# Attention over paged keys on one core: value products of four key heads in one group, and loops of two stages written out

### Which function is being tuned?

```python
q, k, v = x @ Wq.T, x @ Wk.T, x @ Wv.T          # 32 query heads, 8 key heads, 128 wide
q, k = rope(rmsnorm(q), pos), rope(rmsnorm(k), pos)
k_all = concat(k_cache[block_table], k)         # 16 pages of 32 cached keys, then 32 new ones
v_all = concat(v_cache[block_table], v)
scores = q @ k_all.T * SCALE, cached keys from cache_seqlens on masked out
o = softmax(scores) @ v_all                     # each key head serves 4 query heads
x = x + o @ Wo.T
...                                             # then a gated MLP with adapters and two adapter layers
```

### What does the change do?

In the attention, the probabilities of the new keys are no longer transposed unit by unit: ScalarE copies them (`copy_new`) side by side for four units, and one transpose of 128 columns serves the four (`transpose_new`). The new values lie in four row blocks to match, which four small loads fill. The value products of a unit come four units behind its transposes and stand in front of the transposes of their step; the four outputs of a group fill one PSUM bank, and one copy of 512 columns takes them out (`out`). Outputs are stored by halves of four heads. The new keys are kept once instead of twice, so a head's keys take 544 columns instead of 576. The passes over pairs in projection and attention are written out one after the other on all engines but SyncE, whose attention loop stays. In the projection, the key tables are built inside the second pass, and the row numbers after the last. SyncE reads four page numbers at a time. Shortened:

```diff
-        def pairs(eng, body, later=lambda: None):
-            body(0, True, 0)
-            later()
-            with eng.Fori(1, PAIRS_Q) as it:
-                body(it, False, 0)
-            body(PAIRS_Q, False, 1)
+        def pairs(eng, body):
+            for it in range(PAIRS):
+                body(it, it == 0, it // PAIRS_Q)
...
+                        if it == 1 and j in KEY_TABLES:
+                            last = table_part(1, 1.0, KEY_TABLES[j])
+                            if KEY_TABLES[j] == 3:
+                                then(last)
...
+        GROUP = 4
         PROBS = 4
+        MIX_LAG = 4
         kg, q = kv["k"], kv["q"]
         vg = [kv["v0"], sb("v_pages1", [P, KCH, HK * D])]
         vn, pn = kv["vn"], kv["pn"]
-        mask = [sb(f"mask{n}", [P, KEYS]) for n in range(2)]
+        mask = sb("mask", [P, KEYS])
...
+        pnew = [sb(f"probs_new{n}", [P, GROUP, SEQ]) for n in range(2)]
...
-        pt = [sb(f"probs_t{n}", [P, KCH, P]) for n in range(2)]
-        o = [sb(f"o_t{n}", [P, HK, P]) for n in range(2)]
+        pt = [sb(f"probs_t{n}", [P, KCH, P]) for n in range(MIX_LAG)]
+        o = [sb(f"o_t{n}", [P, GROUP, P]) for n in range(2)]
...
+        def mix_bank(g, r=None):
+            at = (6 + g % 2) * BANK
+            return ps[:, at:at + BANK] if r is None else ps[:, at + r * P:at + r * P + P]
+        CHUNK = [c // CPH * WIDE + KHALF + c % CPH * P for c in range(KCH)]
         def pairs(eng, body, last=False):
-            body(0, True, False)
-            with eng.Fori(1, PAIRS - last) as it:
-                body(it, False, False)
-            if last:
-                body(PAIRS - 1, False, True)
+            for it in range(PAIRS):
+                body(it, it == 0, last and it == PAIRS - 1)
...
+                def load_v_new(b, n):
+                    by_head = lambda v: v.rearrange("s (g r d) -> s g r d", g=HALVES, r=GROUP)
+                    for r in range(GROUP):
+                        sp.dma_start(by_head(vn[n][r * SEQ:r * SEQ + SEQ, :])[:, :, r, :],
+                                     by_head(s["v"][bass.ds(b * SEQ, SEQ), :])[:, :, r, :]).then_inc(vn_in[n], 16)
...
+                def values(b, n):
+                    if late(b, 3):
+                        sp.wait_ge(pv_done, (b - 2) * HK)
+                    load_v_new(b - 1, 1 - n)
+                def step(b, n):
+                    if late(b, 2):
+                        sp.wait_ge(k_lo_done, (b - 1) * HK)
+                        sp.wait_ge(q_lo_done, (b - 1) * HK)
+                    load_new(sp, s, kv, b, n)
+                    if late(b, 3):
+                        store(b - 3, 0)
+                    pages(b, n, 0, 4)
+                    if late(b, 3):
+                        store(b - 3, 1)
+                    values(b, n)
+                    pages(b, n, 4, 4)
+                    pages(b, n, 8, 4)
...
-                        nc.tensor.transpose(ps[:, (4 + b) * BANK + c * P:(4 + b) * BANK + c * P + P],
-                                            src[:, CHUNK[c]:CHUNK[c] + P], ident)
-                    wait(pe, o_done, u - 1)
-                    nc.tensor.transpose(ps[0:SEQ, (6 + b) * BANK:(6 + b) * BANK + P], src[:, NEW:NEW + SEQ], ident)\
-                      .then_inc(pt_done, 1)
+                        last = nc.tensor.transpose(ps[:, (4 + b) * BANK + c * P:(4 + b) * BANK + c * P + P],
+                                                   src[:, CHUNK[c]:CHUNK[c] + P], ident)
+                    last.then_inc(pt_done, 1)
+                def transpose_new(it, j):
+                    g = j // GROUP
+                    pe.wait_ge(pnew_done, it * UNITS + j + 1)
+                    wait(pe, o_done, it * GROUPS + g - 1)
+                    nc.tensor.transpose(mix_bank(g, 0), pnew[g % 2][:, :, :].rearrange("p r k -> p (r k)"), ident)\
+                      .then_inc(pn_done, 1)
                 def mix(it, j):
-                    u, n, h, b = it * UNITS + j, j // HK, j % HK, j % 2
+                    u, n, h = it * UNITS + j, j // HK, j % HK
+                    g, r = j // GROUP, j % GROUP
                     if h == 0:
                         pe.wait_ge(v_in[n], (it + 1) * 16 * KCH)
-                        pe.wait_ge(vn_in[n], (it + 1) * 16)
+                        pe.wait_ge(vn_in[n], (it + 1) * 16 * GROUP)
+                    if r == 0:
+                        pe.wait_ge(pn_out, it * GROUPS + g + 1)
                     pe.wait_ge(pt_out, u + 1)
-                    dst = ps[:, (6 + b) * BANK + P:(6 + b) * BANK + 2 * P]
+                    dst, cols = mix_bank(g, r), slice(h * D, h * D + D)
                     for c in range(KCH):
-                        nc.tensor.matmul(dst, vg[n][:, c, h * D:h * D + D], pt[b][:, c, :], start=(c == 0), stop=False)
-                    nc.tensor.matmul(dst, vn[n][:, h * D:h * D + D], pn[b][:, :], start=False, stop=True)\
-                      .then_inc(pv_done, 1)
+                        nc.tensor.matmul(dst, vg[n][:, c, cols], pt[r][:, c, :], start=(c == 0), stop=False)
+                    nc.tensor.matmul(dst, vn[n][:, cols], pn[g % 2][:, :], start=False, stop=True).then_inc(pv_done, 1)
                 def body(it, first, last):
                     for j in range(UNITS):
+                        if j >= MIX_LAG:
+                            mix(it, j - MIX_LAG)
+                        elif not first:
+                            mix(it - 1, j - MIX_LAG + UNITS)
                         transposes(it, j)
-                        if j >= 1:
-                            mix(it, j - 1)
-                        elif not first:
-                            mix(it - 1, UNITS - 1)
+                        if j % GROUP == GROUP - 1:
+                            transpose_new(it, j)
                         ahead(scores, it, j, AHEAD, last)
                 for j in range(AHEAD):
                     scores(0, j)
                 pairs(pe, body, last=True)
-                mix(PAIRS - 1, UNITS - 1)
+                for j in range(UNITS - MIX_LAG, UNITS):
+                    mix(PAIRS - 1, j)
...
-                    wait(act, pv_done, u - 1)
-                    nc.scalar.activation(pt[b][:, :, :].rearrange("p c x -> p (c x)"), bank(ps, 4 + b), ACT.Copy)
-                    nc.scalar.activation(pn[b][0:SEQ, :], ps[0:SEQ, (6 + b) * BANK:(6 + b) * BANK + P], ACT.Copy)\
+                    if j % GROUP == GROUP - 1:
+                        g = j // GROUP
+                        act.wait_ge(pn_done, it * GROUPS + g + 1)
+                        wait(act, pv_done, (it * GROUPS + g - 1) * GROUP)
+                        nc.scalar.activation(pn[g % 2][:, :], mix_bank(g, 0), ACT.Copy).then_inc(pn_out, 1)
+                    wait(act, pv_done, u + 1 - MIX_LAG)
+                    nc.scalar.activation(pt[j % MIX_LAG][:, :, :].rearrange("p c x -> p (c x)"), bank(ps, 4 + b), ACT.Copy)\
                       .then_inc(pt_out, 1)
+                def copy_new(it, j):
+                    act.wait_ge(prob_done, it * UNITS + j + 1)
+                    if j % GROUP == 0:
+                        wait(act, pn_done, it * GROUPS + j // GROUP - 1)
+                    src = pr[j % PROBS][:, :].rearrange("p (g x) -> p g x", g=2)[:, :, 0:KHALF]
+                    nc.scalar.activation(pnew[j // GROUP % 2][:, j % GROUP, :].rearrange("p (g x) -> p g x", g=2), src,
+                                         ACT.Copy).then_inc(pnew_done, 1)
                 def body(it, first, last):
                     for j in range(UNITS):
...
                             copy_out(it, j - 2)
                         elif not first:
                             copy_out(it - 1, j - 2 + UNITS)
+                        if j >= 1:
+                            copy_new(it, j - 1)
+                        elif not first:
+                            copy_new(it - 1, UNITS - 1)
...
-                def out(it, j):
-                    u, n, h = it * UNITS + j, j // HK, j % HK
-                    dve.wait_ge(pv_done, u + 1)
-                    if h == 0:
-                        wait(dve, o_st[n], it * 16)
-                    at = (6 + j % 2) * BANK + P
-                    nc.vector.tensor_copy(o[n][:, h, :], ps[:, at:at + P]).then_inc(o_done, 1)
+                def out(it, g):
+                    dve.wait_ge(pv_done, (it * GROUPS + g + 1) * GROUP)
+                    wait(dve, o_st[g % 2], (it * 2 + g // 2) * 16)
+                    nc.vector.tensor_copy(o[g % 2][:, :, :].rearrange("p r x -> p (r x)"), mix_bank(g)).then_inc(o_done, 1)
...
-                        if at(OUT_LAG):
-                            out(*at(OUT_LAG))
+                        if at(OUT_LAG) and (j - OUT_LAG) % GROUP == GROUP - 1:
+                            out(at(OUT_LAG)[0], at(OUT_LAG)[1] // GROUP)
                         ahead(rest_k, it, j, K_REST, last)
                         if at(1):
                             inverse(*at(1))
                         if j % HK == 0:
```

(114 more changed lines are left out.)

23 lines of the change are left out of this document (11 added, 12 removed).

### What did one profiled run look like?

The page is one execution under the profiler, slowest core; times in us unless marked ns, Lnnn a source line. Parts: engine busy times, 40 slices in busy tenths (PEclk is TensorE's granted clock), DMA queues, the critical chain, the costliest instruction groups (busy, mean ns, idle before and its releaser), DMA issues. The chain is left out here.

```text
span 1467.4 us, 32046 instructions
## 1 busy us (share of the span) xinstructions
PE 1410.2 (96%) x9304; PEld 1255.5 (86%) x9304; DVE 1029.0 (70%) x2344; ACT 911.0 (62%) x2166; POOL 833.8 (57%) x1127
## 2 busy tenths in 40 slices
PE   5999999999999999999999999989999989999999
PEld 3878888878999999999999999987888867877787
DVE  8989999708999999989999998966233223344324
ACT  5878888737888888878888887865224033232321
POOL 6646566547787787777878777727100055463500
PEclk8999999999999999999999999999999999999999
DMA  5222325287898889888888987948440053264311
GB/s 170 87 87 115 143 86 199 79 304 238 278 298 280 270 267 288 289 267 270 271 286 286 297 276 243 285 182 326 187 161 12 0 201 116 70 196 133 116 51 58
DMA packets 194528, 284.96 MB, mean 194 GB/s; under 512 B 17441, under 2 KB 153377, under 8 KB 188962
## 3 DMA queue, kind: packets, MB, share of 16 engines
q1 hardware_dynamic: 163490, 184.27, 38.4%
q0 software_dynamic: 30976, 99.90, 20.2%
HBM read 240.06 MB, written 44.04 MB: 194 GB/s over the span
## 5 line engine op out<-in xcount | busy, mean ns | idle before, releaser
L850 PE MATMUL ps<-probs_t,v_pages 128*128 128x128 f32 x2048 | 273.3, 277 | 4.8 <-DMA v_pages<-in_v_rows,v_rows_now 2.9
L901 ACT ACTIVATE probs<-probs,low 128x544 f32<-128x544 f32 x256 | 192.1, 750 | 112.2 <-DVE low L945 110.0
L850 PEld LDWEIGHTS ps<-probs_t,v_pages 128*128 128x128 f32 x2048 | 251.3, 193 | 8.8 <-DMA v_pages<-in_v_rows,v_rows_now 3.1
L938 DVE TENSOR_TENSOR k_lo<-k_pages,k_hi 128x576 fp32r<-128x576 f32 x256 | 198.5, 776 | 43.9 <-ACT k_hi L878 43.9
L121 PE MATMUL ps<-k_hi,q_lo 128*128 128x272 f32 x512 | 172.1, 336 | 16.2 <-DVE k_lo L938 7.8
L945 DVE CUSTOM_DVE_ANT_0 probs<-ps,mask 128x544 f32<-128x544 f32 x256 | 182.9, 714 | 0.0
L932 DVE TENSOR_SCALAR probs<-probs,inv 128x544 f32<-128x544 f32 x256 | 149.2, 583 | 38.4 <-PE ps L123 4.8
L878 ACT ACTIVATE k_hi<-k_pages 128x576 fp32r<-128x576 f32 x256 | 170.6, 667 | 4.8 <-DMA k_pages<-in_k_pages 3.9
L121 PE MATMUL ps<-w_qkv_hi,x_lo 128*128 128x512 f32 x384 | 160.3, 417 | 9.7 <-POOL w_qkv_lo L606 8.3
L223 POOL DMA_INDIRECT v_pages<-in_v_rows,v_rows_now x128 | 130.4, 1018 | 58.5 <-issue 31.6
L210 POOL DMA_INDIRECT k_pages<-in_k_pages,k_rows_now x128 | 130.4, 1019 | 55.2 <-issue 29.3
(11 more groups left out here) (158 smaller groups left out, 3260.6 us busy)
## 6 DMA issues: line engine op xcount, KB each, us to landing
k_pages<-in_k_pages SPq DMA_DIRECT2D x384, 128.0 KB
q_scratch<-k_pages SPq DMA_DIRECT2D x8, 2048.0 KB, 7.3
q<-q_scratch SPq DMA_DIRECT2D x32, 512.0 KB
o_scratch<-o_t SPq DMA_DIRECT2D x32, 512.0 KB
o_in<-o_scratch SPq DMA_DIRECT2D x16, 1024.0 KB, 8.8
w_qkv<-in_w_qkv SPq DMA_DIRECT2D x11, 1024.0 KB, 8.9
w_gu<-in_w_gu SPq DMA_DIRECT2D x22, 512.0 KB, 4.1
k_pages<-k_scratch SPq DMA_DIRECT2D x64, 128.0 KB
```

Source lines behind the costliest of these rows:

```text
L850: nc.tensor.matmul(dst, vg[n][:, c, h * D:h * D + D], pt[b][:, c, :], start=(c == 0), stop=False)
L901: nc.scalar.activation(p[:, :], p[:, :], ACT.Exp, bias=low[b][:, 0:1], scale=-1.0, accum_out=tot[b][:, :]).then_inc(exp_done, 1)
L938: nc.vector.tensor_tensor(k_lo[j % RING][:, :, :], kg[n][:, :, h, :], k_hi[j % RING][:, :, :], ALU.subtract)\
```

### What were the times without the change?

| what | value |
|---|---|
| time, median of 3 runs | 1468.07 us (1467.19 to 1468.63) |
| profiled execution, its own time | 1469.24 us |
| its span in the trace | 1467.4 us |
| mean granted TensorE clock, share of full speed | 0.986 |
| TensorE matmul busy | 1410.2 us (96%) |
| VectorE busy | 1029.0 us (70%) |
| ScalarE busy | 911.0 us (62%) |
| GpSimd busy | 833.8 us (57%) |
| data moved by DMA | 284.96 MB, mean 194 GB/s |

### What was predicted before the run?

TensorE was taken as the bound, with a circle through VectorE close behind. TensorE-bound (gain 27 us, loss 3) gave 1444 us, circle-bound (gain 8, loss 3) about 1463; the likeliest lay between, 1456, range 1438 to 1471.

### What happened to the run time?

Slower: a run takes 4.8% more time than it did.

The changed kernel takes 1536.57 us (median of four runs, 1535.01 to 1538.5) against 1468.35 us of the kernel before, a ratio of 1.048 with a 95% interval from 1.046 to 1.0499. It is slower by 68 us. The forecast was 1456 us.

The account below looks back on a forecast made before the run.

Parts of the forecast that it names:

- TensorE looks like the bound: In the attention, TensorE was taken to start a head's transposes every 2.43 us without idling, 2.50 us on average.
- The matmuls that the change takes out: Transposes of the new keys' probabilities on TensorE: 192 fewer at 0.11 us each were to give 21 us.
- the forecast saving of TensorE: TensorE alone was to gain 27 us, to 1441 us: 21 from fewer transposes and 6 from written-out loops.
- The circle over VectorE: Attention's exponential, reciprocal, normalisation and mask: 2.39 us a head, rising to 2.47 with the wide output copy; gain 8 us.
- The loss of 3 us at the end of the stage: At the attention's end, the last four value products wait for the last group's transposes: about 3 us lost.
- Written-out loops: Writing loops out was to give back TensorE's idle 0.46 us at some 14 loop turns, 6 us in all.
- strongest way: The wide copy costs 0.5 us more in the VectorE circle, not 0.3; circle 2.52 us, kernel slower at 1476 us.

### Why was the prediction wrong?

The main cause: in the attention GpSimd was the bound, not TensorE, and the change gave GpSimd waits that it had not had. GpSimd splits the queries and gathers pages in one queue, in order. In the kernel before this queue was full for 19.87 us of a sequence of 20.15 us, and every wait of TensorE between 400 and 960 us ended about 0.1 us behind one of GpSimd's subtractions; two added subtractions a sequence, 0.53 us each, made the kernel before 48 us slower. After the change GpSimd waited 42.6 us for key pages between 400 and 960 us, where it had not waited for them before, and a sequence took 22.32 us. With eight of twelve page loads left out, these waits went and the changed kernel took 1493.6 us in place of 1536.6; with all pages loaded, but four loads of new values moved behind them, it took 1508.2 us. With the eight loads left out and GpSimd's copies of row numbers taken out as well it took 1460.2 us.

Point by point:

- "TensorE looks like the bound" is the step that failed. It rested on TensorE's steps of 2.43 us without idle time; GpSimd, busy for 79% of the same stretch where TensorE was busy for 98%, does not occur in the forecast. GpSimd's 79% was a full queue: gaps of 0.30 us between two gathers and 0.81 us behind each copy of row numbers belong to its work. TensorE was close behind, as eight steps of 2.43 us are 19.44 us of the sequence's 20.15 us. The Trainium skill, in "Perfetto Trace Analysis", section "Identifying the Most-Contended Engine", takes the busy percentage as the measure of GpSimd's load. Here the measurements differ from that, since the engine at 79% was the one that bound, and they decide.
- The matmuls that the change takes out were sized right and were worth nothing. 192 transposes went (9304 matmuls before, 9112 after), and in the changed kernel a step of TensorE fell from 2.43 to 2.31 us, or 2.51 us with the group's transpose, as forecast. The time went into waiting: 2.97 us at a stretch for GpSimd's split behind the value gather. A second wait was in no term of the forecast either: the value product behind a group's transpose needs ScalarE's copy of its result. With eight page loads left out and GpSimd's copies of row numbers taken out, TensorE waited for that copy (0.49 us at 520.04), a step with the group's transpose took 3.04 to 3.17 us, and a head 2.50 us on average, as in the kernel before. So even with GpSimd relieved the forecast saving of TensorE did not show in its pace.
- The circle over VectorE (exponential, reciprocal, normalisation, mask) was to lengthen from 2.39 to 2.47 us a head. The wide copy holds VectorE for 0.60 us, as estimated, but the sum was wrong: it added 0.3 us on every fourth head and did not take the copy of 0.28 us off the other three. Turns of 2.33 us, and of 2.62 us with the copy, make 2.40 us. In the changed kernel TensorE's waits were not for this circle.
- The loss of 3 us at the end of the stage came: from the last score product to the output projection it is 11.65 us before and 14.34 us after.
- Written-out loops were to give 6 us, 0.46 us of idle time at each loop's turn. That idle time was a wait for GpSimd: TensorE started at 681.55, 0.10 us behind the end of a subtraction of GpSimd. With the attention's loops put back, the changed kernel took 1531.8 us, 5 us less: there they gave nothing. The projection, also written out, ends 3.8 us earlier (the first scores start at 325.30 us, before at 329.11 us); this was not tried alone.
- The forecast had no term for what the change moved on GpSimd and SyncE, and that decided the time. The value product stands four units further back, so the value buffers come free later, and the value gather went from behind the eighth query split of a sequence to behind the fourth. Before, GpSimd gathered values while the next pages landed; now it meets the next sequence's pages with nothing else to do, and the gather delays the last four splits and the scores, on which the release of the key buffers hangs. On SyncE, stores and four loads of new values stand between the pages. With only these four loads moved behind the pages, GpSimd's waits for pages fell to 3.5 us, and the kernel took 1508.2 us.
- The "strongest way" to end slower, a wide copy of more than 0.6 us, was not the one that came, and its 1476 us is 60 us short.

Other trials set limits to this account. Taking SyncE's wait for the query splits from the front of its loads gained nothing (1537.6 us), because the key buffers came free no earlier. Putting the stores behind the pages too made it 1765.2 us, because output copies then waited for stores. The value gather's new place, tried alone in the kernel before, gave 1718.9 us, but by values that came too late (207.1 us of TensorE's waits), which the changed kernel avoids by its lag. So how the 68 us divide between the gather's new place and SyncE's new order is not settled. The rows put the larger growth at the gather: the stretch from GpSimd's first to its last split of a sequence went from 13.97 to 19.67 us, while the stretch from SyncE's load of queries to the issue of the last page went from 16.4 to 17.4 us. Taking the pages' lateness away gave 28 us back with all bytes loaded and 43 us without eight of the pages; shortening GpSimd's own work gave 33 us on top of the 43.

### What carries over to other kernels?

Before a saving is booked, look at the timeline of every in-order queue over one turn of the pipeline, start to start, and add up its work: a queue without a free stretch may be the bound, whatever its busy share, and it is when the others' waits end right behind its instructions. A deeper lag between two stages holds buffers longer, so ask which loads wait for these buffers, in which queue they stand, and what stands behind them there.

### What did the runs show of the hardware?

GpSimd's busy time is well under the time that it holds its queue: gathers with spans of 0.94 us start 1.25 us apart (525.13, then 526.38 in the kernel before). The Trainium skill, in "Perfetto Trace Analysis", section "GPSIMD Engine Instruction", advises timing GpSimd's instructions by the spacing of their starts; the trace agrees.

Its rounding copy of 128 columns took 0.29 us, or 0.80 us where VectorE's subtraction of keys ran (in the changed kernel GpSimd's copy from 517.17 to 517.97, VectorE's subtraction from 517.11 to 517.82). Between 420 and 620 us of the changed kernel the 22 such copies that ran beside a subtraction of keys took 0.70 us on average, the 50 others 0.37 us. With eight page loads left out and the copies of row numbers taken out, GpSimd's pairs of copy and subtraction took up to 1.26 us each (533.68 to 534.94); this may be why taking these copies out gave less than their length, but no run tried it alone. The Trainium skill, in "SBUF — State Buffer", section "SBUF: two separate sides", says that GpSimd and VectorE share a pair of ports which one of them locks for a whole instruction, two-input VectorE operations against a GpSimd operation that reads among them; the trace agrees, with 0.80 against 0.29 us.

After a stop of 2.97 us that ended at 539.35 TensorE ran at the lower of its levels, 1.2 GHz, for some 3 us; three stretches of the changed kernel, TensorE alone (length, PE busy, granted clock, DMA share, GB/s):

```profile
528.00:536.00 8.00, 8.00 (x72) 1.00 0.68 176
539.40:542.50 3.10, 3.10 (x14) 0.50 0.98 371
543.50:546.00 2.50, 2.50 (x24) 1.00 0.48 132
```

So such a stop can cost more than its length: the six score matmuls of a head take 1.49 us there (539.35 to 540.84) and 0.85 us at full clock (543.22 to 544.07). Not every stop does: after another of 2.97 us, which ended at 472.15, the granted clock stayed at 1.00. Of the 13 stops of 2.6 us or more between 400 and 960 us that ended with scores, 7 were followed by score matmuls of 0.43 us in place of 0.29 us.
